# Cross-attention kernel: a third x buffer and earlier x loads, the last output tiles shared with VectorE, V projected two steps later

## The edit

The x tiles get three buffers instead of two, and the x load of unit v moves from step 4v + 9 to step 4v + 5. V is projected two steps later (half a unit w in step 2w - 1 instead of 2w - 3), so the split context gets a third buffer too, and the ring of banks is renumbered to suit. In the last batch ScalarE writes the first half of each output tile and VectorE the second half, and each half has a semaphore that its store waits for.

```diff
--- before.py
+++ after.py
@@ -47,6 +47,8 @@
 SB = T // STEP
 SU = UNIT // STEP
 MASKS = 5
+CS = 3
+XS = 3
 CU = UNIT // CHUNK
 QUARTER = P // 4
 VS = 4
@@ -146,9 +148,9 @@
         minus_half, minus_one, eps = (sb(name, [P, G], F32) for name in ("minus_half", "minus_one", "eps"))
 
         ctx_raw = [sb(f"ctx_raw{i}", [P, G, UNIT], F32) for i in range(2)]
-        ctx_hi = [sb(f"ctx_hi{i}", [P, G, UNIT], F16) for i in range(2)]
-        ctx_lo = [sb(f"ctx_lo{i}", [P, G, UNIT], F16) for i in range(2)]
-        x_sb = [sb(f"x_sb{i}", [P, G, UNIT], F32) for i in range(2)]
+        ctx_hi = [sb(f"ctx_hi{i}", [P, G, UNIT], F16) for i in range(CS)]
+        ctx_lo = [sb(f"ctx_lo{i}", [P, G, UNIT], F16) for i in range(CS)]
+        x_sb = [sb(f"x_sb{i}", [P, G, UNIT], F32) for i in range(XS)]
         mask = [sb(f"mask{i}", [P, UNIT], F32) for i in range(MASKS)]
         masked = [sb(f"masked{i}", [P, UNIT], BF16) for i in range(2)]
         q_sb = [sb(f"q_sb{i}", [P, G, 2, UNIT], F16) for i in range(2)]
@@ -191,7 +193,7 @@
         q_bias_ready, y_bias_psum, y_bias_ready = sem("q_bias_ready"), sem("y_bias_psum"), sem("y_bias_ready")
         ident_zeroed, neg_zeroed = sem("ident_zeroed"), sem("neg_zeroed")
         ctx_loaded = [sem(f"ctx_loaded{i}") for i in range(2)]
-        x_loaded = [sem(f"x_loaded{i}") for i in range(2)]
+        x_loaded = [sem(f"x_loaded{i}") for i in range(XS)]
         mask_loaded = [sem(f"mask_loaded{i}") for i in range(MASKS)]
         stored = [sem(f"stored{i}") for i in range(UB)]
         ctx_hi_done, ctx_lo_done, masked_done = sem("ctx_hi_done"), sem("ctx_lo_done"), sem("masked_done")
@@ -207,6 +209,7 @@
         y_proj, y_masked, z_done = sem("y_proj"), sem("y_masked"), sem("z_done")
         aggregated, rstd_chain, rstd_done = sem("aggregated"), sem("rstd_chain"), sem("rstd_done")
         out_done = sem("out_done")
+        last_out = [sem(f"last_out{g}") for g in range(G)]
 
         def w_block(matrix, co, ci):
             return (matrix * G + co) * G + ci
@@ -227,7 +230,7 @@
             return ring[2 * (j - 5) % 3][:, :]
 
         def v_bank_of(w):
-            return ring[(2 * (2 * w - 3) + 1) % 3][:, :]
+            return ring[(2 * (2 * w - 1) + 1) % 3][:, :]
 
         def y_bank_of(y):
             return ring[(2 * (2 * y + 10) + 1) % 3][:, :]
@@ -239,15 +242,15 @@
                 if not late and i + 5 < UNITS * 4:
                     v, j = (i + 5) // 4, (i + 5) % 4
                     return (k_lo_done, v * G + j + 1) if j < G else (q_lo_done, v * G + j - 1)
-                if late and i % 2 == 1 and -3 <= i <= 2 * UNITS * 2 - 5:
-                    return v_hi_done, (i + 3) // 2 + 1
+                if late and i % 2 == 1 and -1 <= i <= 2 * UNITS * 2 - 3:
+                    return v_hi_done, (i + 1) // 2 + 1
                 if late and i % 2 == 0 and i >= 10:
                     return y_masked, (i - 10) // 2 + 1
                 turn -= 3
             return None
 
         def v_of(at, lag=0):
-            return at.item(-3 + lag, 2, SB // 2, UNITS * 2)
+            return at.item(-1 + lag, 2, SB // 2, UNITS * 2)
 
         def o_of(at, lag=0):
             return at.item(5 + lag, 2, SB // 2, UNITS * 2)
@@ -272,7 +275,7 @@
             return at.item(-2, 4, UB, UNITS)
 
         def x_load_of(at):
-            return at.item(9, 4, UB, UNITS)
+            return at.item(5, 4, UB, UNITS)
 
         def rstd_of(at):
             return at.item(28, SB, 1, N)
@@ -353,7 +356,10 @@
 
                 def store(g):
                     n, v = bv
-                    wait(sp, at, out_done, UB * G, n * UB * G + v * G + g + 1)
+                    if n < N - 1:
+                        wait(sp, at, out_done, UB * G, n * UB * G + v * G + g + 1)
+                    else:
+                        wait(sp, at, last_out[g], UB, v + 1)
                     sp.dma_start(out_v[at.b + n, :, :, tokens(v)].rearrange("g p t -> p g t")[:, g, :],
                                  out_tiles[v][:, g, :]).then_inc(stored[v], 16)
 
@@ -374,9 +380,9 @@
                 if v_x is not None:
                     v = v_x
 
-                    wait(sp, at, z_done, UB * G, (v - 1) * G)
-                    sp.dma_start(x_sb[v % 2][:, 0, :], x_v[at.b + v // UB, :, 0, tokens(v)]) \
-                      .then_inc(x_loaded[v % 2], 16)
+                    wait(sp, at, z_done, UB * G, (v - XS + 1) * G)
+                    sp.dma_start(x_sb[v % XS][:, 0, :], x_v[at.b + v // UB, :, 0, tokens(v)]) \
+                      .then_inc(x_loaded[v % XS], 16)
                 if j is not None:
 
                     wait(sp, at, qk_proj, SB, j + 1)
@@ -384,8 +390,8 @@
                     load_context(at, 1)
                 if v_x is not None:
                     v = v_x
-                    sp.dma_start(x_sb[v % 2][:, 1, :], x_v[at.b + v // UB, :, 1, tokens(v)]) \
-                      .then_inc(x_loaded[v % 2], 16)
+                    sp.dma_start(x_sb[v % XS][:, 1, :], x_v[at.b + v // UB, :, 1, tokens(v)]) \
+                      .then_inc(x_loaded[v % XS], 16)
                 if bv is not None:
                     store(0)
                 if w is not None:
@@ -417,9 +423,9 @@
 
                     wait(pool, at, y_masked, UB * G, y + 1)
                     if g == 0:
-                        wait(pool, at, x_loaded[v % 2], UB // 2, v // 2 + 1, 32)
+                        wait(pool, at, x_loaded[v % XS], 0, v // XS + 1, 32)
                     wait(pool, at, out_done, UB * G, y - 2 * UB * G + 1)
-                    pool.tensor_tensor(z_sb[v // UB % 2][:, v % UB, g, :], y_sb[:, :], x_sb[v % 2][:, g, :], ALU.add) \
+                    pool.tensor_tensor(z_sb[v // UB % 2][:, v % UB, g, :], y_sb[:, :], x_sb[v % XS][:, g, :], ALU.add) \
                         .then_inc(z_done, 1)
 
                 w = v_of(at, 1)
@@ -451,8 +457,8 @@
                     wait(pool, at, ctx_hi_done, UB, v + 1)
                     for ci in range(G if v else 1):
                         wait(pool, at, ctx_hi_done, UB, v + 1)
-                        pool.tensor_tensor(ctx_lo[v % 2][:, ci, :], ctx_raw[v % 2][:, ci, :],
-                                           ctx_hi[v % 2][:, ci, :], ALU.subtract).then_inc(ctx_lo_done, 1)
+                        pool.tensor_tensor(ctx_lo[v % CS][:, ci, :], ctx_raw[v % 2][:, ci, :],
+                                           ctx_hi[v % CS][:, ci, :], ALU.subtract).then_inc(ctx_lo_done, 1)
                 r = scores_of(at, 1)
                 if r is not None:
 
@@ -471,8 +477,8 @@
                 v = ctx_split_of(at)
 
                 wait(act, at, ctx_loaded[v % 2], UB // 2, v // 2 + 1, 32)
-                wait(act, at, v_proj, SB // 2, 2 * (v - 1))
-                nc.scalar.activation(ctx_hi[v % 2][:, :, :], ctx_raw[v % 2][:, :, :], ACT.Copy) \
+                wait(act, at, v_proj, SB // 2, 2 * (v - CS + 1))
+                nc.scalar.activation(ctx_hi[v % CS][:, :, :], ctx_raw[v % 2][:, :, :], ACT.Copy) \
                     .then_inc(ctx_hi_done, 1)
 
             def copy_weights(order):
@@ -546,9 +552,10 @@
 
                     wait(act, at, rstd_done, 3, 3 * n + 3)
                     wait(act, at, stored[v], 1, n + 1, 32)
-                    for g in range(G):
+                    for g in range(G if n < N - 1 else 1):
                         nc.scalar.activation(out_tiles[v][:, g, :], z_sb[n % 2][:, v, g, :], ACT.Identity,
-                                             bias=shift[:, g:g + 1], scale=rstd[:, g:g + 1]).then_inc(out_done, 1)
+                                             bias=shift[:, g:g + 1], scale=rstd[:, g:g + 1]) \
+                            .then_inc(out_done if n < N - 1 else last_out[0], 1)
                 if at.i in (-4, -3):
                     copy_weights(at.i + 6)
 
@@ -645,6 +652,14 @@
                         for g in range(G):
                             ins = dve.bn_aggr(mean_var[:, g, :], stats[:, g, :, :])
                         ins.then_inc(aggregated, 1)
+                bv = out_of(at)
+                if bv is not None and bv[0] == N - 1:
+                    n, v = bv
+
+                    wait(dve, at, rstd_done, 3, 3 * n + 3)
+                    wait(dve, at, stored[v], 1, n + 1, 32)
+                    dve.tensor_scalar(out_tiles[v][:, 1, :], z_sb[n % 2][:, v, 1, :], rstd[:, 1:2], shift[:, 1:2],
+                                      ALU.mult, ALU.add).then_inc(last_out[1], 1)
                 if at.i in (-3, -2):
                     split_weights(at.i + 5)
                 if at.i == 1:
@@ -789,7 +804,7 @@
                     emptied = ring_emptied(2 * at.i - 3)
                     if emptied:
                         pe.wait_ge(*emptied)
-                    project(qk_bank_of(j), 1 if j % 4 < G else 0, j % 2, ctx_hi[v % 2], ctx_lo[v % 2],
+                    project(qk_bank_of(j), 1 if j % 4 < G else 0, j % 2, ctx_hi[v % CS], ctx_lo[v % CS],
```

(2 more changed lines are left out.)

## The computation

```python
def attn(q, k, v, masks, W_in, b_in, W_out, b_out):       # q = k = v = ctx
    nc = T // 64
    qh, kh, vh = (proj(t, W, b) for ...)                   # (N, nc, 64, 8, 32)
    scores = einsum('bnqhd,bnkhd->bnhqk', qh, kh) / sqrt(32)
    scores = scores + where(mask_of_key > 0, 0.0, -1e9)
    p = softmax(scores, axis=-1)
    out = einsum('bnhqk,bnkhd->bnqhd', p, vh).reshape(N, T, C)
    out = out @ W_out.T + b_out
    return out.transpose(0, 2, 1) * masks

out = attn(ctx, ctx, ctx, mask, ...) + x                   # (N, C, T)
mu, var = mean and variance of out over T
return (out - mu) * rsqrt(var + 1e-5)
```

## Baseline

| what | before |
|---|---|
| median of 3 runs | 1129.86 us (1129.76 to 1131.29) |
| profiled execution: its own time, its span | 1130.24 us, 1128.5 us |
| TensorE matmul busy | 1088.4 us, 96% |
| VectorE busy | 1034.6 us, 92% |
| GpSimd busy | 882.6 us, 78% |
| ScalarE busy | 852.1 us, 76% |
| share of TensorE in the chain that ended last | 93% |
| mean DMA traffic | 109 GB/s |

### Profiler output for the unedited kernel

One profiled execution on the slowest core, in us unless ns is written; L12 is line 12 of the kernel. 1 busy time (PEld: TensorE's weight loads), 2 busy tenths in 40 slices (PEclk: granted clock), 3 DMA queues, 4 the chain that ended last, 5 costly groups with the idle time before them and its releaser, 6 DMA issues.

```text
span 1128.5 us, 67619 instructions
## 1 busy us (share of the span) xinstructions
PE 1088.4 (96%) x29976; PEld 715.3 (63%) x29976; DVE 1034.6 (92%) x1906; ACT 852.1 (76%) x1482; POOL 882.6 (78%) x840
## 2 busy tenths in 40 slices
PE   6999999999999999999999999999999999999982
PEld 4666666666666666666666666666666666666651
DVE  4999999999999999999999999999999999999983
ACT  5777687777878778687787868778687787878764
POOL 2678788778778888788788778888788788778773
PEclk9999999999999999999999999999999999999987
DMA  4222243332423324243332434324243332423224
GB/s 131 69 70 87 81 137 100 118 114 86 151 85 120 115 97 144 80 136 103 117 121 80 143 88 125 115 97 144 79 136 103 114 120 85 152 84 119 87 70 150
DMA packets 66948, 122.86 MB, mean 109 GB/s; under 512 B 8288, under 2 KB 9312, under 8 KB 66656
## 3 DMA queue, kind: packets, MB, share of 16 engines
q1 hardware_dynamic: 66656, 118.52, 33.1%
HBM read 84.94 MB, written 33.55 MB: 105 GB/s over the span
## 4 chain that ended last, share of the span: by engine, by line
PE 93%; DVE 3%; issue 2%; ACT 1%; DMA 1%; POOL 0%; SPq 0%; ACTq 0%; DVEq 0%; POOLq 0%
PE ring_bank L692 42%; PE ring_bank L812 15%; PE t_bank L767 13%; PE o_bank L753 10%; PE s_bank L728 9%; PE s_bank L719 4%; DVE probs L607 1%; DMA w_rows<-in_L_xattn_W_in_dram 1%; ACT w_t L550 0%; DVE pt_lo L619 0%; DVE row_max L594 0%; DVE row_sum L600 0%; POOL z_sb L422 0%; DVE q_sb L587 0%; DVE stats L641 0%
## 5 line engine op out<-in xcount | busy, mean ns | idle before, releaser
L462 POOL TENSOR_TENSOR probs<-probs,row_inv 128x512 f32<-128x512 f32 x256 | 270.7, 1058 | 110.2 <-DVE row_inv L614 110.1
L507 ACT ACTIVATE pt_hi<-t_bank 128x512 f16<-128x512 f32 x256 | 154.6, 604 | 187.6 <-PE t_bank L767 187.6
L594 DVE TENSOR_REDUCE row_max<-s_bank 128x8 f32<-128x512 f32 x256 | 175.3, 685 | 49.4 <-PE s_bank L728 47.0
L428 POOL TENSOR_TENSOR v_sb<-v_whole,v_sb 128x512 f16<-128x512 f32 x128 | 148.4, 1159 | 70.2 <-ACT v_whole L501 68.7
L422 POOL TENSOR_TENSOR z_sb<-y_sb,x_sb 128x512 f32<-128x512 f32 x128 | 163.0, 1273 | 21.1 <-DVE y_sb L631 12.6
L607 DVE TENSOR_TENSOR probs<-s_bank,row_max 128x512 f32<-128x512 f32 x256 | 174.4, 681 | 0.0
L619 DVE TENSOR_TENSOR pt_lo<-t_bank,pt_hi 128x512 f16<-128x512 f32 x256 | 166.6, 651 | 8.1 <-ACT pt_hi L507 5.9
L767 PE MATMUL t_bank<-ident,probs 128*128 128x128 f32 x1024 | 168.9, 287 | 4.7 <-DVE pt_lo L619 3.0
L600 DVE TENSOR_REDUCE row_sum<-probs 128x8 f32<-128x512 f32 x256 | 173.0, 676 | 0.0
L454 POOL TENSOR_TENSOR ctx_lo<-ctx_raw,ctx_hi 128x512 f16<-128x512 f32 x127 | 145.6, 1168 | 30.5 <-ACT ctx_hi L475 30.3
L539 ACT ACTIVATE probs<-probs 128x512 f32<-128x512 f32 x256 | 162.7, 636 | 4.4 <-DVE probs L607 3.7
(11 more groups left out here) (62 smaller groups left out, 2147.8 us busy)
## 6 DMA issues: line engine op xcount, KB each, us to landing
ctx_raw<-in_ctx_dram SPq DMA_DIRECT2D x128, 256.0 KB, 3.1
x_sb<-in_x_dram SPq DMA_DIRECT2D x128, 256.0 KB, 3.1
mask<-in_mask_Bx1x_ff_dram SPq DMA_DIRECT2D x64, 256.0 KB, 3.2
out_dram<-w_rows SPq DMA_DIRECT2D x64, 256.0 KB, 2.4
out_dram<-w_t SPq DMA_DIRECT2D x64, 256.0 KB, 2.3
w_rows<-in_L_xattn_W_in_dram SPq DMA_DIRECT2D x3, 256.0 KB, 5.7
w_rows<-in_L_xattn_W_out_dram SPq DMA_DIRECT2D x1, 256.0 KB, 6.4
b_in_col<-in_L_xattn_b_in_dram SPq DMA_DIRECT2D x1, 3.0 KB, 5.1
```

What stands on the lines that cost most here:

```text
L462: pool.tensor_tensor(p3, p3, inv, ALU.mult).then_inc(normed, 1)
L594: dve.tensor_reduce(by_row(row_max[r % 2]), s_rows(r), AX.X, ALU.max).then_inc(max_done, 1)
```

## Measured

Change in run time: -0.49%.

| kernel | median | runs | ratio to before (95% interval) |
|---|---|---|---|
| before | 1130.87 us (1129.76 to 1132.71) | 7 | |
| changed | 1124.56 us (1122.09 to 1126.84) | 7 | 0.9951 (0.9936 to 0.9967) |

The change makes the kernel about 5.5 us faster, with an interval of 3.7 to 7.2 us (1130 us times the ratio's distance from 1). The profiled execution of the changed kernel took 1126.19 us with a span of 1124.1 us; before it was 1130.24 and 1128.5 us, so the two traces lie 4.4 us apart.

The account below looks back on a forecast made before the run. TensorE, busy 1006.1 of 1010 us, was taken to bound the middle, so only the two ends could move: 2.0 + 3.5 + 0.8 - 0.3 = 6.0 us faster, 1123.8 us, range 1121.6 to 1126.2.

Parts of the forecast that it names:

- the long TensorE-bound middle: Between 60 and 1070 us: TensorE busy 1006.1 of 1010 us sets its own pace; the change adds and removes no work.
- the last unit's x was late: End: x load queued behind the previous batch's stores; four steps sooner, the add starts near 1110.4 us, 3.5 us gained.
- The start: First V projection's 1.4 us wait and about 1.5 us of work leave the query projection's way; 2.0 of 2.9 us gained.
- The projection moved to the drain: After the last Q and K projections, 1070 to 1100 us: the V projection reappears, about 0.3 us of it shows as loss.
- The way to the other side: Drain: V delays score steps by 1.5 us and more, last unit's output waits; 1129.5 us or little above; slower 0.02.
- the output tiles: End: last eight tiles ready about 2.9 us sooner, but one queue needs 2.39 + 2.44 us for their stores; 0.8 us gained.

## Looking back

### Why the prediction was right, and where its terms were off

The forecast was 6.0 us faster, as a sum of four terms at the two ends of the kernel, with the long TensorE-bound middle left as it was. The measured ratio of 0.9951 (0.9936 to 0.9967) is 5.5 us, with an interval of 3.7 to 7.2.

**Main cause: the last unit's x was late (forecast 3.5 us, measured 3.3).** In the kernel before, SyncE issued that load at 1108.52 us, behind stores that had to wait for ScalarE's output tiles; GpSimd's add followed the masked y that it also needs by 3.38 us. With the load four steps sooner the gap is 0.08 us. (The forecast's 3.5 us put the add at 1110.4 us, 0.1 us ahead of the masked y at 1110.51.) From the end of the last unit's first masked y to the end of the span it is 17.9 and 17.8 us in the two traces of the kernel before, and 14.6 us both with all x loads moved alone and with the last unit's load moved alone. Moving the x loads alone made the kernel 5.8 us faster, at a ratio of 0.9949 (0.9934 to 0.9965); moving the one load of the last unit alone made it 2.6 us faster, at 0.9977 (0.9964 to 0.9989), and took the whole wait away in the trace. With the x loads left where they were and V moved alone the wait stayed (4.67 us of GpSimd idle time) and the ratio was 0.9990 (0.9976 to 1.0004).

**The start (forecast 2.0 us, measured about 1.7).** V's first projection waited for split weights and stood before the next query projection. From the first query-weight transposes to the first score step, the four traces with V in its old place took 14.5, 15.3, 14.0 and 15.0 us, the four with V two steps later 12.8, 13.1, 12.7 and 13.3 us: 1.7 us between the means. The forecast counted 2.0 of 2.9 us; the rows it read give 2.7 (1.40 us of wait and 1.32 us from 16.68 to 18.00). Its reason for not counting all of it held: a new wait of 1.12 us for the next unit's split context took a part back.

**The projection moved to the drain (forecast 0.3 us lost, measured at most 0.7).** The forecast took the idle time of TensorE and VectorE there for room. VectorE sets the pace there, but TensorE stands in its loop of scores, maximum, exponential and transpose, so a projection ahead of the scores reaches VectorE in part: three waits of 0.20, 0.21 and 0.26 us in the trace with V moved alone. Two traces that ran the drain at full clock, of the changed kernel and of the kernel with only the x loads moved, took 33.98 and 33.27 us for it; the first has 0.5 us of TensorE's pauses in it that the second doesn't have, so 0.7 us is an upper bound from one pair of traces. Start and drain together leave V a gain of 1 us, which fits the 1.1 us of V moved alone (2.7 us faster to 0.5 us slower). The way to the other side that the forecast named, the projection's full 1.5 us and more lost in the drain and the last unit waiting for those steps, is not what the traces show: the last unit's first add came 4.2 us sooner (1109.67 us against 1113.89).

**The step that failed: the output tiles (forecast 0.8 us, measured 0.1 in the traces).** The forecast saw rightly that ScalarE's 2.9 us would not all come back, but took the issue of eight stores in one queue to be the limit. By the traces the limit is the transfer itself: in the three read for it (before, changed, and changed but with ScalarE writing all tiles) the 16 DMA engines were fully busy for four microseconds of the last stores, at 376 to 382 GB/s, and at that rate the 8 x 256 KB = 2.1 MB need about 5.5 us however fast the tiles are ready. ScalarE alone makes a half tile of 256 KB in 0.73 us (2.92 us for four), which is already 360 GB/s. With VectorE's share taken back the time from the last statistics to the end of that traffic stayed at 9.3 us. To the end of the span it is 10.2 us in both traces of the changed kernel and 10.3 us in four of the six in which ScalarE writes all tiles; in the other two (V moved alone, and the changed kernel with ScalarE writing all tiles) the last store landed late and it is 11.4 and 11.6 us, for a reason that is not shown. The times leave it open: with VectorE's share taken back the ratio to before was 0.9953 (0.9937 to 0.9970), with it 0.9944 (0.9927 to 0.9962). The Trainium skill, "DMA: Bandwidth & Descriptors", section "Measured", has a load of 16 MB by a single core reach 425 GB/s and one of 1 MB 341, both issued from GpSimd; the 376 to 382 GB/s of these stores, issued from SyncE, lie between. The Trainium skill, "Trainium Kernel Development and Optimization", section "Key Constraints", says that the issuing queues share the same 16 DMA engines and that issuing from several saves only issue time; no run here tried a second queue, but the engines' share of 1.0 leaves little for it to gain.

The terms as measured make 3.3 + 1.7 + 0.1 - 0.7 = 4.4 us. That lies inside the interval, toward its lower end. All four terms of the forecast erred to the hopeful side, by 1.6 us together, so that the measured 5.5 us came as near to its 6.0 is partly luck. Whether the rest of the 5.5 us is noise or comes from the other 63 earlier x loads is not settled: all x loads moved gave 4.0 to 7.5 us, as much as the whole change, the last one alone 1.2 to 4.1 us, and no trace shows the middle of the kernel any faster with the loads moved.

### What to carry to other kernels

A load that stands in the same in-order queue behind stores inherits everything that those stores wait for; in a drain, where steps get short, look at when the last loads are issued rather than at how long they take. An engine added to the last output writes gained 0.1 us here, where the writes already kept the DMA engines full, so compare tile bytes per tile time with the rate of the last stores first. Work moved from a start where it stood on the chain to a drain where its engine has gaps is not free there if that engine is a member of the loop that sets the drain's pace.

### What the runs showed of the hardware that was not expected

TensorE's granted clock fell to 0.50 (1.2 of 2.4 GHz) for some microseconds of the drain in six of the eight traces, and not in the other two. The same kernel did both: the changed kernel's first trace has granted clocks of 0.55 and 0.60 between 1100 and 1104 us, its second stays at 1.00 until the last matmuls. In the kernel before, busy time by stretch:

```profile
1092.00:1094.00 2.00, 1.15 (x52) 0.85 (x52) 2.00 (x5) 0.75 (x3) 0.93 (x1) 0.99 0.28 100
1094.00:1096.00 2.00, 1.06 (x5) 1.00 (x6) 2.00 (x6) 2.00 (x5) 1.52 (x2) 0.50 0.00 0
1096.00:1098.00 2.00, 2.00 (x7) 0.60 (x4) 1.36 (x4) 1.45 (x3) 2.00 (x3) 0.50 0.35 131
```

TensorE had been busy 1.15 of 2 us just before its clock fell, with gaps in which it waited for VectorE (0.91 us, and 1.50 us across the fall); at half clock it was busy without a gap from 1094.94 us on, where that wait ended. In the second trace of the changed kernel it was busy 0.83 and 1.57 of 2 us in its stretch from 1092 to 1096 us and kept its clock. At full clock, the stretch from step 251's row maximum to the last unit's first masked y took 33.3 and 34.0 us; with the half clock, and in most of these traces pauses of TensorE as well, 34.5 to 36.0.

TensorE also made pauses for which the profile shows no releaser, 6 to 10 of over 0.15 us in each trace, of up to 1.44 us each and 3.7 to 6.2 us in sum. All 62 stand at 27 of TensorE's 29,976 matmuls, so they recur at the same places, with lengths that differ between executions. One in the first trace of the changed kernel stood behind the last V projection:

```profile
1086.33 0.45 PE L743 MATMUL s_bank<-k_sb,q_sb 32*64 32x64 f16 x36
1088.03 0.67 PE L743 MATMUL s_bank<-k_sb,q_sb 32*64 32x64 f16 x60 [1.25 <-issue]
```

The same matmul waits 0.23 us in the second trace of that kernel, 0.15 to 0.96 us in four others, V in its old place or its new one, and not at all in two. All 62 pauses ended 1.2 to 1.6 us behind the end of a 16 KB transfer in the DMA queue that the profile names "instruction" (here it ran from 1085.55 to 1086.45 us, and the matmuls went on at 1088.03). By chance about one in ten would. So the pauses go together with the loading of instructions; that they are caused by it no run has tried.

Half clock, pauses and the arrival of the first weights (first query-weight transpose between 6.56 and 8.13 us) are together of the size of the spread of 3 to 8 us between runs of one kernel; what decides them was not tried.
